# Two recurrent layers on one core: the order of the cell's scan and tanh against the output gate's sum and sigmoid

### What is the reference?

```python
# layer 0, one step                      # layer 1, one step
a = x_t @ Wx + b + h @ Wh                fused = sigmoid(concat([x_t, h]) @ w_W + w_b)
i, f, o = sigmoid(a[:, 0:3H]) in thirds  hid, out = split(fused, 2)
g = tanh(a[:, 3H:])                      mem = x_t @ wx_W + wx_b + hid * (h @ wh_W + wh_b)
c = f * c + i * g                        h = out * h + (1 - out) * tanh(mem)
h = o * tanh(c)
x = x + hs(layer 0);  x = x + hs(layer 1)
```

### What was edited?

On VectorE the cell's scan moves ahead of the sum of the output gate, and on ScalarE the tanh of the cell ahead of that gate's sigmoid. The semaphore that releases the product of both is now raised by the sigmoid, the later of the two on ScalarE, and is renamed.

```diff
@@ ScalarE, slot(t)
                     act.activation(even(cell_terms_at), z_g[:, :], ACT.Tanh, scale=1 / ACC).then_inc(cell_terms, 1)
+                    act.wait_ge(cell_ready, t + 2)
+                    act.activation(t_cell[:, :], odd(cell), ACT.Tanh)
                     act.wait_ge(z_o_ready, t + 1)
-                    act.activation(o_gate[:, :], z_o[:, :], ACT.Sigmoid, scale=1 / ACC)
-                    act.wait_ge(cell_ready, t + 2)
-                    act.activation(t_cell[:, :], odd(cell), ACT.Tanh).then_inc(cell_tanh, 1)
+                    act.activation(o_gate[:, :], z_o[:, :], ACT.Sigmoid, scale=1 / ACC).then_inc(out_factors, 1)
@@ VectorE, slot(t)
                 if l0:
-                    dve.wait_ge(o_summed, t + 1)
-                    add_parts(z_o, s_o[par][:, tt], z_o_ready)
                     dve.wait_ge(cell_terms, 2 * t + 2)
                     V.tensor_tensor_scan(out=cell[:, :], data0=i_pairs[:, :], data1=cell_terms_at[:, :], initial=0.0,
                                          op0=ALU.mult, op1=ALU.add).then_inc(cell_ready, 1)
+                    dve.wait_ge(o_summed, t + 1)
+                    add_parts(z_o, s_o[par][:, tt], z_o_ready)
                 if l1:
                     dve.wait_ge(hid_summed, u + 1)
                     add_parts(z_hid, s_hid[par][:, tt], z_hid_ready)
                 if l0:
-                    dve.wait_ge(cell_tanh, t + 1)
+                    dve.wait_ge(out_factors, t + 1)
                     V.scalar_tensor_tensor(out=h_part(h0_parts, 0), in0=halves(o_gate[:, :]), scalar=VS,
                                            in1=halves(t_cell[:, :]), op0=ALU.mult, op1=ALU.mult).then_inc(h0_high, 1)
```

More of the change, by code:

```diff
@@ L124, in recurrent_layers @@
         f_ready, i_ready, h0_high = sem("f_ready"), sem("i_ready"), sem("h0_high")
-        cell_terms, cell_ready, cell_tanh = sem("cell_terms"), sem("cell_ready"), sem("cell_tanh")
+        cell_terms, cell_ready, out_factors = sem("cell_terms"), sem("cell_ready"), sem("out_factors")
         h0_whole, h0_ready = sem("h0_whole"), sem("h0_ready")
```

### Where does the old version spend its time?

The page is one execution under the profiler, slowest core; times in us unless marked ns, Lnnn a source line. Parts: engine busy times, 40 slices in busy tenths (PEclk is TensorE's granted clock), DMA queues, the critical chain, the costliest instruction groups (busy, mean ns, idle before and its releaser), DMA issues.

```text
span 1209.9 us, 91497 instructions
## 1 busy us (share of the span) xinstructions
PE 1172.9 (97%) x38725; PEld 1129.3 (93%) x38725; DVE 1004.9 (83%) x7695; ACT 771.3 (64%) x4102; POOL 334.4 (28%) x1041
## 2 busy tenths in 40 slices
PE   4999999999999999999999999999999999999995
PEld 3999999999999999999999999999999999999994
DVE  5788888888888888888888888888888888888886
ACT  4566666666666666666666666666666666666663
POOL 6222222222222222232232222222222222222211
PEclk8999999999999999999999999999999999999996
DMA  6000000000000000000000000000000000000000
GB/s 262 5 9 9 5 9 9 9 9 5 9 9 9 9 9 5 9 9 9 10 10 5 9 9 9 9 9 5 9 9 9 9 9 5 9 9 9 10 9 7
DMA packets 6089, 17.93 MB, mean 15 GB/s; under 512 B 784, under 2 KB 4912, under 8 KB 5296
## 3 DMA queue, kind: packets, MB, share of 16 engines
q1 hardware_dynamic: 5680, 12.09, 2.6%
HBM read 7.89 MB, written 4.19 MB: 10 GB/s over the span
## 4 chain that ended last, share of the span: by engine, by line
PE 96%; DVE 1%; issue 1%; POOL 1%; ACT 1%; DMA 0%; POOLq 0%; SPq 0%; DVEq 0%; ACTq 0%
PE b_i_hid L422 32%; PE b_f_o L422 28%; PE b_g_out L422 23%; PE b_mem L422 12%; DMA xs<-x 0%; POOL chosen L206 0%; DVE mem L407 0%; DVE h_all L343 0%; ACT mix_pairs L298 0%; ACT hid_fours L293 0%; DVE z_hid L316 0%; DVE h_parts L349 0%; DVE h_parts L353 0%; POOL x_parts L219 0%; POOL x_parts L222 0%
## 5 line engine op out<-in xcount | busy, mean ns | idle before, releaser
L422 PE MATMUL b_i_hid<-h_parts,wh_parts 128*128 128x16 f16 (+2 forms) x12288 | 545.8, 172 | 16.7 <-DVE h_parts L353 9.2
L422 PEld LDWEIGHTS b_i_hid<-h_parts,wh_parts 128*128 128x128 f16 x12288 | 421.1, 96 | 41.5 <-DVE h_parts L353 23.6
L422 PE MATMUL b_f_o<-h_parts,wh_parts 128*128 128x32 f16 (+1 forms) x8192 | 375.3, 177 | 1.1 <-issue 0.6
L422 PE MATMUL b_g_out<-h_parts,wh_parts 128*128 128x32 f16 (+1 forms) x8192 | 360.8, 175 | 0.7
L422 PEld LDWEIGHTS b_g_out<-h_parts,wh_parts 128*128 128x128 f16 x8192 | 278.2, 96 | 1.9 <-issue 1.1
L422 PEld LDWEIGHTS b_f_o<-h_parts,wh_parts 128*128 128x128 f16 x8192 | 273.6, 96 | 6.8 <-issue 1.3
L316 DVE TENSOR_REDUCE z_hid<-b_i_hid 128x16 f32<-128x32 f32 x512 | 98.2, 192 | 123.9 <-PE b_i_hid L422 123.9
L293 ACT ACTIVATE hid_fours<-z_hid 128x16 f32<-128x16 f32 x512 | 118.7, 232 | 118.5 <-DVE z_hid L316 118.4
L281 ACT ACTIVATE f_gate<-z_f 128x16 f32<-128x16 f32 x512 | 110.8, 216 | 128.7 <-DVE z_f L316 128.7
L422 PE MATMUL b_mem<-h_parts,wh_parts 128*128 128x32 f16 (+1 forms) x4096 | 180.1, 175 | 0.2 <-issue 0.2
L288 ACT ACTIVATE o_gate<-z_o 128x16 f32<-128x16 f32 x512 | 110.4, 216 | 103.6 <-DVE z_o L316 100.8
(11 more groups left out here) (55 smaller groups left out, 2109.7 us busy)
## 6 DMA issues: line engine op xcount, KB each, us to landing
out<-xs SPq DMA_DIRECT2D x32, 128.0 KB, 1.9
xs<-x SPq DMA_DIRECT2D x1, 3840.0 KB, 17.2
stage<-wx SPq DMA_DIRECT2D x1, 1024.0 KB, 4.9
stage<-wh SPq DMA_DIRECT2D x1, 1024.0 KB, 5.7
stage<-wx SPq DMA_DIRECT2D x1, 768.0 KB, 7.1
stage<-wh SPq DMA_DIRECT2D x1, 768.0 KB, 8.5
xs<-x SPq DMA_DIRECT2D x1, 256.0 KB, 5.1
bias<-biases SPq DMA_DIRECT2D x2, 8.0 KB, 4.3
```

Of the source, the lines that this page charges most:

```text
L422: return nc.tensor.matmul(o, w, rhs, start=start, stop=True, skip_group_check=True)
```

### How fast was the old version?

| quantity | value |
|---|---|
| median of 3 executions | 1209.64 us |
| the profiled execution's own time | 1211.57 us |
| its span | 1209.9 us |
| mean granted clock of TensorE, share of full speed | 0.983 |
| PE busy (matmul) | 1172.9 us, 97% |
| PEld busy (weight load) | 1129.3 us, 93% |
| DVE busy (VectorE) | 1004.9 us, 83% |
| ACT busy (ScalarE) | 771.3 us, 64% |
| POOL busy (GpSimd) | 334.4 us, 28% |

### What was expected?

It took a once-a-step ring of VectorE and TensorE as the bound; no work is removed, and a lateness of 0.00 to 0.02 us over 512 steps, taken as some 3 us, gave 1212 us, range 1205 to 1225.

### Did it help?

Run time stayed within half a per cent, up by 0.33%.

| kernel | median, us | range, us | runs |
|---|---|---|---|
| before | 1210.88 | 1204.99 to 1213.82 | 11 |
| after | 1214.30 | 1210.86 to 1219.05 | 11 |

The ratio after to before is 1.0033, 95% interval [1.0018, 1.0048]: slower, by some 3.4 us in 512 steps, which is 0.007 us a step. The profiled execution of after took 1215.9 us (before 1211.57). Its granted clock is 0.986 against 0.983, so a lower clock of TensorE is not the reason.

The account below looks back on a forecast made before the run.

Parts of the forecast that it names:

- a ring through VectorE and TensorE: Once a step VectorE prepares states, TensorE multiplies, VectorE sums the parts; claimed to bound the kernel where the change acts.
- The last factor moves from 0.05 us of slack to about none: Before h0's high part on VectorE: last factor, 0.05 us ahead before, now ends just about at that instruction's start.
- a hand-over of 0.04 us: Between engines: 0.04 us from the scan's end on VectorE to the tanh on ScalarE, also used towards h0's high part.
- What releases the sigmoid: On ScalarE: z_o ends at 601.79, the output sigmoid starts at 601.83, after the tanh at 601.73, and ends at 602.05.
- The prediction's own sum: On VectorE: sigmoid's end at 602.05 plus hand-over puts h0's high part at 602.09, against 602.08 before.
- a quarter of a range of 0 to 10 us: Lateness of 0.00 to 0.02 us over 512 steps gives 0 to 10 us; a quarter, some 3 us, was expected.
- The case it called likeliest: Whole kernel: time within 0.5% of the kernel before, chance 0.63.
- No source of a gain: Nothing TensorE waits for comes earlier, as the scan feeds only the tanh and next step's product; faster by over 0.5%: 0.07.

### Why was the prediction right, and which terms were off?

The main cause of the measured 3.4 us (ratio 1.0033 [1.0018, 1.0048]): the output sigmoid, now behind the cell's tanh on ScalarE, ends just late enough to be the last thing that layer 0's product waits for in most steps, where before it was VectorE's own order behind z_hid, the sum for layer 1's hidden gate. In one step of the trace the product starts 0.03 us after the sigmoid's end and 0.12 us instead of 0.11 after z_hid's start, and the second product of the same factors 0.09 instead of 0.08 after it; over 504 steps the second product comes 0.017 us later behind z_hid in the mean. With the product released by the tanh and fed the gate of the step before, all else in the changed order, the kernel took 1.0005 [0.9984, 1.0025] times the kernel before, while the changed kernel on the same chip took 1.0053 [1.0031, 1.0074].

- *What bounds the step*: the prediction said a ring through VectorE and TensorE, not TensorE's 97% busy time. Right for most of the time: delays of the product that sum to 28.5 us lengthened the kernel by 22 us (tanh ahead of the sigmoid, VectorE's order as before), and delays that sum to 48.2 us lengthened it by 37 us (scan ahead of the sum, ScalarE's order as before).
- *The last factor moves from 0.05 us of slack to about none*: right, and this carried the forecast. The slack used a hand-over of 0.04 us, read from VectorE to ScalarE; from ScalarE to VectorE it measured 0.03, so the slack was 0.06. The change brings the scan forward by some 0.06 us and the tanh by some 0.05, measured from the layer 1 scan that opens the step, but it puts the sigmoid behind that tanh, and what was gained on one factor is lost on the other.
- *What releases the sigmoid*: mis-read, without harm. The prediction let the sum z_o, which the sigmoid reads, start it 0.10 us after the tanh, for 0.22 us, an end 0.32 after the tanh's start. In the trace it starts 0.13 after the tanh, though z_o had ended 0.07 before, and lasts 0.20: an end at 0.33. With VectorE's order as before, the sum was done far ahead (z_o ended 0.29 us before the sigmoid's start), and the distance was still 0.12, so ScalarE's own spacing of two activations sets it. The Trainium skill, page "ScalarE: Activation LUTs", section "What ACT_TABLE_LOAD costs", says that back-to-back activations overlap by about 93 ns; this trace agrees for the pair of tanh and sigmoid, 0.22 less 0.13, or 0.09 us.
- *The size*: 3 us forecast (1212 us in all), 3.4 measured (1214.3), 6.4 when both kernels were run again on one chip. That 3 met 3.4 is luck in part. The prediction's own sum put the product 0.01 us later, which over 512 steps is 5 us, and it took a quarter of a range of 0 to 10 us without working the quarter out. In the trace the lateness up to the second product sums to 8.5 us, of which 3.4 and 6.4 arrived. Half of the 0.017 us stands ahead of the product (0.008) and half between it and the second product (0.009): this second half the prediction had not counted. The case it called likeliest, within 0.5%, came true at 0.33%; the second comparison, 0.53%, lies just outside.
- *No source of a gain*: held. An earlier scan feeds only the tanh and the next step's product of the forget gate. With the product released by the tanh, the tanh ended 0.14 us before the product's start (0.09 in the kernel before), and the ratio was still 1.0005 and 1.0007: the earlier tanh earned nothing that the runs resolve.

The pair of edits belongs together. Each half alone leaves one factor waiting on the old order of the other engine: ScalarE's half costs 1.9%, VectorE's 3.2%. With both, the factors are ready almost as early as before, and the remainder is what was measured.

### What carries over to other kernels?

When an instruction needs two factors, moving one ahead on an engine that makes both moves the other behind: read the end of the later one, not the start of the earlier. Before moving work towards an instruction, find what releases it in the present trace; here the factor already had 0.09 us to a start that z_hid set, so an earlier factor could earn nothing. An instruction can wait without any idle time in the profile while its predecessor on the engine is still running; compare distances of start to start, over many steps, and beside them the duration of the same instruction in both traces.

### What did the runs show of the hardware?

- A second activation of 16 values started 0.12 to 0.13 us after the first even with its input ready long before, where the first read SBUF (the cell's tanh and the output sigmoid, in either order). The tanh of g started 0.08 us behind the sigmoid of i (601.15 and 601.23 in the kernel before), which is shorter and reads PSUM. The spacing on ScalarE is not one number; whether the source or the length sets it was not isolated.

```profile
601.15 0.19 ACT L283 ACTIVATE i_pairs<-b_i_hid 128x16 f32<-128x16 f32 x1
```

- Three instructions were recorded longer where another engine released them than where their input was ready, whether or not the trace shows idle time ahead of them. The output sigmoid had a mean of 216 ns before, where z_o released it, and 200 ns after, behind the tanh. The tanh of the cell had 217 ns before, released by the scan with no idle time on ScalarE (first line below), and 200 ns with VectorE's half alone, where its scan was long done (second line). The product took 170 ns behind z_hid and 180 ns released by ScalarE, and the next instruction followed 0.09 instead of 0.08 us later. Why was not isolated. Lengths differ elsewhere too (the sum z_o has a mean of 183 ns before and 165 after), so a length is a sign of a hidden wait only together with the distance from start to start.

```profile
L290 ACT ACTIVATE t_cell<-cell 128x16 f32<-128x16 f32 x512 | 111.1, 217 | 0.0
L290 ACT ACTIVATE t_cell<-cell 128x16 f32<-128x16 f32 x512 | 102.4, 200 | 0.0
```

- The hand-over from ScalarE's end to VectorE's start was 0.03 us in each trace where it was the last release.
